# Layer-0 projections of a recurrent two-layer model: batch loop unrolled, GpSimd and ScalarE interleave two tensors, VectorE's normalisation split around the rotary products

## The chip, the cores and the metric

The kernel runs on one core of one Trainium2 chip. The metric is the device time of one execution in microseconds. The engines are named as in the profile: PE (TensorE), DVE (VectorE), ACT (ScalarE), POOL (GpSimd) and SP (SyncE, which here only issues transfers).

## The reference

Two layers on x of 8 sequences of 512 tokens and 256 features. Layer 0 is `x + s * silu(f)`, where s and f are two causal attentions of 16 heads on the normalised x. Only their projections matter here:

```python
xn = _layernorm(x)
kv_d, q_d = xn @ w_kv_d, xn @ w_q_d                # 256 -> 32 each
k_p, q_p, v = kv_d @ w_k_u, q_d @ w_q_u, kv_d @ w_v_u
k_r, q_r = rope(xn @ w_rope_k), rope(q_d @ w_rope_q)
q, k = concat(q_p, q_r), concat(k_p, k_r)          # attention of s
# attention of f: q, k and v are products of xn with (scaled) columns of Wa
```

`rope(x)` is x times a cosine table plus x with its halves exchanged times a sine table. Layer 1 is a segment-wise linear attention with memory and a routed spline network; it takes most of the time, from about 1280 us on, and the change does not touch it.

## The kernel before, in words

The program is a row of blocks, one behind the other, with a barrier of all engines between them: load_layer0 (weights, to 24 us), project_layer0 (this document's subject, 24 to 325 us), attend_layer0, gate_layer0 and recur_layer1. In each block every engine has its own written-out stream of instructions, and semaphores tie them together; the order on an engine is the order of its code, nothing plans it.

project_layer0 goes through the 8 sequences ("batches") and writes, for each of four tensors (0 and 1: q and k of the attention, rotary; 2 and 3: q and k of ffn), three bfloat16 parts (high, middle, low, whose sum is the float32 value) to DRAM, and the values v of both attentions. by_pairs (L151) runs a function over the batches: two written out, a hardware loop over turns of two (L157), two written out.

One batch, by engine:

- **PE** (L498 on): products q_f and k_f of ffn (L504 to L507) into PSUM banks 4 to 7; q_a and q_b for the rotary q into banks 0 to 3 (L512); kr_a, k_a and kr_b for the rotary k into banks 4 to 7 (L519); the attention's values into banks 0 and 1 (L527) once DVE has read the first rotary product (rope_terms, L526); the turning (transposing) of the next batch's xn into banks 4 and 5 (turn_x, L471 to L474) once DVE has read the second (L530); the values of ffn into banks 2 and 3 (L532); the latent product of the next batch (L534). All products are recorded at L466.
- **DVE** (L441): `normalise` for the next batch: bn_stats (L429), bn_aggr (L433), then, when POOL has the inverse deviation, the scaling of x to xn (L438, four instructions). Then, for q and for k, four multiplications of PSUM with the tables into rc (L454) and rs (L455). rc and rs have one buffer, so each set waits until POOL has summed the one before (L452).
- **POOL** (L349): inverse deviation of the next batch (L345, L347); then for tensors 2, 3, 0, 1 in this order (ORDER, L298): for 0 and 1 the sum full = rc + rs (L356), then rest = full - high (L359), then low = rest - middle (L361).
- **ACT** (L408): copies the ffn products from PSUM to full (L411); splits three tensors one after the other, for each high = bfloat16(full) (L387) and middle = bfloat16(rest) (L389), the middle waiting for POOL's rest; copies the attention's values (L399), the turned x (L371), the values of ffn, the latent product (L375); then splits the fourth tensor. A split waits until the tensor's stores of the batch before have landed (L386).
- **SP** (L311): waits for the next batch's xn and loads the x after it into the one x buffer (L304), then issues 24 stores of parts (L323), each behind its part's semaphore, and two stores of values (L326).

The core of POOL's and DVE's batch:

```python
for n, tensor in enumerate(ORDER):        # POOL, ORDER = (2, 3, 0, 1)
    if tensor < 2:
        full[tensor] = rc + rs            # L356, after rope_terms
    rest[tensor] = full - part_high       # L359, after ACT's high
    part_low = rest - part_middle         # L361, after ACT's middle
```

Of the kernel before, what the change touches and what calls it, by code (L numbers as in the profile page):

```python
# [11 lines left out]
ALU = mybir.AluOpType  # L12
# [3 lines left out]
P = 128  # L16
B, S, HID = 8, 512, 256
# [80 lines left out]
def wait_apart(eng, sem, value, seen):  # L98

    eng.wait_ge(sem, value)  # L100
    eng.sem_inc(seen, 1)
# [36 lines left out]
PAR = 2  # L138
# [12 lines left out]
def by_pairs(eng, first, step):  # L151

    if first:
        first(0, 0)
    for p in range(PAR):
        step(0, p, False)
    with eng.Fori(1, B // PAR - 1) as turn:  # L157
        for p in range(PAR):
            step(turn, p, False)
    for p in range(PAR):  # L160
        step(B // PAR - 1, p, p == PAR - 1)
# [103 lines left out]
def project_layer0(nc, ps, seen, w, cst, col, A, parts_dram, v_dram):  # L265
# [3 lines left out]
    with ExitStack() as ctx:  # L269
# [9 lines left out]
        rc = t.sb("p_rc", [P, NHALF, S])  # L279
        rs = t.sb("p_rs", [P, NHALF, S])  # L280
# [55 lines left out]
        def _(pool):  # L336
# [11 lines left out]

            def batch(turn, p, last):  # L349
                if not last:  # L350
                    inv_std(turn, p + 1)
                for n, tensor in enumerate(ORDER):
                    if tensor < 2:

                        wait_apart(pool, rope_terms, upto(turn, p, 2, tensor + 1), seen)
                        nc.gpsimd.tensor_tensor(full[tensor][:, :, :], rc[:, :, :], rs[:, :, :], ALU.add).then_inc(rope_full, 1)  # L356

                    wait_apart(pool, hi_ready, upto(turn, p, 4, n + 1), seen)
                    nc.gpsimd.tensor_tensor(rest[tensor][:, :, :], full[tensor][:, :, :], part[tensor][:, 0, :, :], ALU.subtract).then_inc(rest_ready, 1)  # L359
                    wait_apart(pool, mid_ready, upto(turn, p, 4, n + 1), seen)  # L360
                    nc.gpsimd.tensor_tensor(part[tensor][:, 2, :, :], rest[tensor][:, :, :], part[tensor][:, 1, :, :], ALU.subtract).then_inc(lo_ready, 1)  # L361
# [4 lines left out]
        def _(act):  # L366
# [10 lines left out]
            def split(turn, p, n):  # L377
# [9 lines left out]
                nc.scalar.activation(part[tensor][:, 0, :, :], full[tensor][:, :, :], ACT.Copy).then_inc(hi_ready, 1)  # L387
                act.wait_ge(rest_ready, upto(turn, p, 4, n + 1))
# [19 lines left out]
            def batch(turn, p, last):  # L408
# [16 lines left out]
        def _(dve):  # L425
            def normalise(turn, p):
# [7 lines left out]
                last.then_inc(var_ready, 1)  # L434
                dve.wait_ge(var_ready, upto(turn, p, 1, 1))
# [4 lines left out]

            def batch(turn, p, last):  # L441
# [5 lines left out]
                for n in range(2):  # L447
                    at = 4 * n
                    dve.wait_ge(rope_psum, upto(turn, p, 2, n + 1))
                    if n or not (early(turn) and p == 0):  # L450

                        dve.wait_ge(rope_full, upto(turn, p, 2, n))  # L452
                    for f in range(NHALF):
                        nc.vector.tensor_tensor(rc[:, f, :], ps[:, at + f, :], cst[:, slice(*col["rope_c"])], ALU.mult)  # L454
                        done = nc.vector.tensor_tensor(rs[:, f, :], ps[:, at + 2 + f, :], cst[:, slice(*col["rope_s"])], ALU.mult)  # L455
                    done.then_inc(rope_terms, 1)
# [1573 lines left out]
```

## Time and profile before

| what | value |
|---|---|
| median of 3 runs | 2940.64 us (2938.78 to 2940.98) |
| the profiled execution: its time | 2939.83 us |
| its span | 2938.0 us |
| projections of layer 0 | about 24 to 325 us |
| mean granted TensorE clock over the span | 0.943 |

The chain that ended last follows the whole program, and the projections are a tenth of it, so the page's shares say little about them: the stage is read from views cut to its window. In the timeline a row is a start, a duration and a group of like instructions; in brackets stands how long the engine was idle before and what ended that. The granted clock of TensorE has two levels, 2.4 GHz (1.0) and 1.2 GHz (0.5); a matmul of 512 float32 columns starts every 0.43 us at the first and every 0.85 us at the second.

### The profile page before, as it was taken

The numbers are of one execution on the slowest core, as the hardware profiler recorded it, in microseconds if no ns is written. First come the engines' busy times: TensorE is split into PE (matmuls) and PEld (weight loads), VectorE is DVE, ScalarE is ACT, GpSimd is POOL, SyncE is SP. The second block draws the span as 40 slices with busy tenths as digits, with TensorE's granted clock in tenths as the row PEclk, the third lists the DMA queues.
The fourth block names the chain that finished last, engine by engine and source line by source line (L and its number), as shares of the span: only waits on it lengthen the run. The fifth ranks groups of instructions, "written<-read, shape, count | busy, mean of one in ns | idle before, by whom it ended". The sixth has DMA issues, their size and how long they took to land.

```text
span 2938.0 us, 50136 instructions
## 1 busy us (share of the span) xinstructions
PE 2532.6 (86%) x17636; PEld 1886.8 (64%) x17636; DVE 2005.3 (68%) x6442; ACT 1576.8 (54%) x2853; POOL 804.3 (27%) x891
## 2 busy tenths in 40 slices
PE   4988499999999444459999999999999999999998
PEld 2444143433334233347888888898888888888887
DVE  3222477777777348868888887676767676767675
ACT  1444277777777412236556555555555555555553
POOL 3666346531121165411111111111111111111111
PEclk9899699999999776679999999999999999999999
DMA  2444455543332264240111120101110102010100
GB/s 84 135 138 143 135 173 181 187 148 116 109 110 79 81 219 174 91 160 21 56 63 41 61 97 33 40 21 40 64 39 23 39 23 82 23 39 23 39 12 10
DMA packets 137540, 246.16 MB, mean 84 GB/s; under 512 B 23504, under 2 KB 96720, under 8 KB 132176
## 3 DMA queue, kind: packets, MB, share of 16 engines
q1 hardware_dynamic: 123344, 215.18, 22.4%
q0 software_dynamic: 13952, 27.82, 3.1%
q8 instruction: 142, 2.33, 0.3%
q14 instruction: 102, 0.84, 0.1%
HBM read 158.42 MB, written 84.49 MB: 83 GB/s over the span
## 4 chain that ended last, share of the span: by engine, by line
PE 45%; DVE 7%; ACT 3%; issue 2%; DMA 0%; SPq 0%; POOL 0%; DVEq 0%; POOLq 0%
PE ps L1441 10%; PE ps L1532 7%; PE ps L1515 6%; PE ps L1503 6%; PE ps L1427 5%; PE ps L1492 4%; PE ps L1474 2%; PE ps L1522 2%; PE ps L1483 2%; DVE m_delta L1766 1%; PE ps L1463 1%; ACT m_at L1634 1%; DVE m_mem L1775 1%; ACT m_kn L1622 1%; ACT m_eq L1614 0%
## 5 line engine op out<-in xcount | busy, mean ns | idle before, releaser
L786 DVE CUSTOM_DVE_ANT_0 a_masked<-ps,a_behind 128x128 bf16<-128x128 f32 (+3 forms) x1024 | 446.8, 488 | 140.6 <-PE ps L672 139.3
L1441 PE MATMUL ps<-m_xT,m_wqk 128*128 128x512 f32 x1536 | 420.6, 410 | 11.1 <-DVE m_own L1940 10.4
L758 ACT ACTIVATE a_p<-ps 128x1024 f32<-128x1024 f32 (+2 forms) x384 | 338.2, 882 | 150.6 <-PE ps L697 148.9
L1393 POOL TENSOR_TENSOR m_pr<-m_near,m_prec 128x512 f32<-128x512 f32 x128 | 133.8, 1046 | 805.3 <-DVE m_prec L1740 805.3
L1642 ACT ACTIVATE m_am<-ps,m_rd 64x128 f32<-64x128 f32 x896 | 263.2, 356 | 91.1 <-DVE m_rd L1761 88.5
L1441 PEld LDWEIGHTS ps<-m_xT,m_wqk 128*128 128x128 f32 x1536 | 270.9, 189 | 57.7 <-DVE m_own L1940 10.7
L672 PE MATMUL ps<-a_k,a_q 96*128 96x128 bf16 (+3 forms) x1024 | 233.2, 310 | 85.8 <-DVE a_rowmax L786 46.5
L1775 DVE TENSOR_TENSOR m_mem<-m_mem,ps 128x258 f32<-128x258 f32 x448 | 184.5, 423 | 124.2 <-PE ps L1515 118.4
L1515 PEld LDWEIGHTS ps<-m_delta,m_kn 128*128 128x128 f32 x1792 | 235.2, 190 | 40.9 <-DVE m_delta L1766 13.0
L1515 PE MATMUL ps<-m_delta,m_kn 128*128 128x129 f32 x1792 | 240.8, 276 | 16.8 <-ACT m_am L1642 12.7
L1503 PE MATMUL ps<-m_mem,m_sg 128*128 128x129 f32 x1792 | 239.7, 276 | 12.7 <-DVE m_mem L1775 12.5
L1532 PE MATMUL ps<-m_wo,m_at 128*128 128x256 f32 x1024 | 244.2, 392 | 2.1 <-DVE m_at L1783 2.1
L1766 DVE SCALAR_TENSOR_TENSOR m_delta<-ps,m_rd,m_v 64x128 f32<-64x128 f32 x768 | 236.3, 348 | 13.5
L617 POOL DMA_DIRECT2D outs<-a_o x256 | 129.1, 511 | 424.1 <-ACT a_o L745 412.1
L672 PEld LDWEIGHTS ps<-a_k,a_q 96*128 96x128 bf16 x1024 | 67.3, 98 | 271.4 <-DVE a_rowmax L786 225.6
L1389 POOL COPY m_sg<-m_sk 128x512 f32<-128x512 f32 x128 | 81.8, 639 | 569.4 <-DVE m_sk L1721 569.4
L1532 PEld LDWEIGHTS ps<-m_wo,m_at 128*128 128x128 f32 x1024 | 232.0, 307 | 2.3 <-issue 2.3
L1503 PEld LDWEIGHTS ps<-m_mem,m_sg 128*128 128x128 f32 x1792 | 217.9, 191 | 17.7 <-DVE m_mem L1775 17.2
L694 PE MATMUL ps<-a_q,a_k 108*128 108x512 bf16 (+3 forms) x1024 | 226.7, 301 | 1.3 <-ACT a_p L758 1.3
L1634 ACT ACTIVATE m_at<-ps,m_share 128x512 f32<-128x512 f32 x128 | 88.1, 688 | 227.9 <-PE ps L1492 227.9
L1427 PE MATMUL ps<-m_wv,m_xT 128*128 128x512 f32 x768 | 194.4, 401 | 0.0
L710 PE MATMUL ps<-a_p,a_v 128*17 128x512 f32 (+3 forms) x2048 | 187.0, 438 | 2.4 <-ACT a_o L745 2.4
(248 smaller groups left out, 4688.0 us busy)
## 6 DMA issues: line engine op xcount, KB each, us to landing
m_xT<-xt_dram SPq DMA_DIRECT2D x32, 1024.0 KB, 5.1
parts<-p_part SPq DMA_DIRECT2D x192, 128.0 KB
a_q<-parts SPq DMA_DIRECT2D x64, 192.0 KB
a_k<-parts SPq DMA_DIRECT2D x64, 192.0 KB
values<-p_v SPq DMA_DIRECT2D x16, 544.0 KB, 4.8
a_v<-values SPq DMA_DIRECT2D x64, 136.0 KB
outs<-a_o POOLq DMA_DIRECT2D x256, 34.0 KB
a_q<-parts SPq DMA_DIRECT2D x64, 128.0 KB
```

The lines of the kernel that those rows point to most:

```text
L672: last = nc.tensor.matmul(ps[:, bank, h * wide:(h + 1) * wide], qs[slot][0:STACK, h0 + h, k * P:(k + 1) * P], ks[slot][0:STACK, h0 + h, 0: ...
L694: nc.tensor.matmul(ps[:, bank, h * wide:(h + 1) * wide], ks[slot][0:STACK + MROWS, h0 + lo + h, k * P:(k + 1) * P], qs[slot][0:STACK + MRO ...
L758: nc.scalar.activation(pt[u % 2][:, h0:h0 + n, START[k]:START[k + 1]], src, ACT.Exp, scale=float(HD) ** -0.5).then_inc(exp_done, 1)
L786: last = nc.vector.tensor_tensor_reduce(masked[:, to:to + wide], ps[:, 4 + at % 2, h * wide:(h + 1) * wide], behind[:, S - wide:S], 1.0, - ...
L1427: last = nc.tensor.matmul(out, lhsT, rhs, start=(i == 0), stop=(i == len(pairs) - 1))
L1441: last = nc.tensor.matmul(ps[:, bank, :], weights, x, start=(c == 0 and n == 0), stop=(c == KC - 1 and n == 2))
L1503: last = nc.tensor.matmul(region(0, WB)[:, h, :], sg[n.par][h][:, s // 2, 2 * (s % 2):2 * (s % 2) + 2, :].rearrange("p a c -> p (a c)"), m ...
L1515: last = nc.tensor.matmul(region(0, WB)[:, h, :], kn[n.par][:, h, s // 2, :], delta[s % 2][:, h, :], start=True, stop=True)
L1532: last = nc.tensor.matmul(ps[:, 4, 0:HID], heads[:, :, i], wo[:, i, :], start=(i == 0), stop=(i == NJ - 1))
L1642: last = nc.scalar.activation(am[n.par][half, s // 2, h, :], region(0, DK, half)[:, h, :], ACT.Copy, scale=rd[half, h:h + 1])
L1766: last = nc.vector.scalar_tensor_tensor(delta[s % 2][half, h, 0:DK], region(0, DK, half)[:, h, :], rd[half, h:h + 1], v[n.par][half, s // ...
L1775: nc.vector.tensor_tensor(mem[:, hs, :], mem[:, hs, :], region(0, WB)[:, hs, :], ALU.subtract).then_inc(mem_ready, 1)
```

## The change

In by_pairs the hardware loop is replaced by writing out all eight batches. rc and rs get two buffers each, one per rotary product. POOL's and ACT's streams are reordered so that they go back and forth between two tensors. DVE's normalise is split: the moments of the next batch stand ahead of the first rotary product, the scaling between the first and the second. The waits on rope_full move to the sums of the batch before. PE's and SP's code is unchanged.

```diff
-    for p in range(PAR):
-        step(0, p, False)
-    with eng.Fori(1, B // PAR - 1) as turn:
-        for p in range(PAR):
-            step(turn, p, False)
-    for p in range(PAR):
-        step(B // PAR - 1, p, p == PAR - 1)
+    for b in range(B):
+        step(b // PAR, b % PAR, b == B - 1)
...
-        rc = t.sb("p_rc", [P, NHALF, S])
-        rs = t.sb("p_rs", [P, NHALF, S])
+        rc, rs = ([t.sb(f"p_{name}{n}", [P, NHALF, S]) for n in range(2)] for name in ("rc", "rs"))
...
             def batch(turn, p, last):
+                take_hi(turn, p, 0)
                 if not last:
                     inv_std(turn, p + 1)
-                for n, tensor in enumerate(ORDER):
...
+                take_hi(turn, p, 1)
+                take_mid(turn, p, 0)
+                add(turn, p, 0)
+                take_mid(turn, p, 1)
+                take_hi(turn, p, 2)
+                add(turn, p, 1)
+                take_mid(turn, p, 2)
+                take_hi(turn, p, 3)
+                take_mid(turn, p, 3)
...
                     nc.scalar.activation(full[2 + n][:, :, :], ps[:, 4 + 2 * n:6 + 2 * n, :], ACT.Copy).then_inc(ffn_full, 1)
-                for n in range(3):
-                    split(turn, p, n)
+                    split_hi(turn, p, n)
+                split_mid(turn, p, 0)
+                split_mid(turn, p, 1)
+                split_hi(turn, p, 2)
                 take_v(turn, p, ATTN)
+                split_mid(turn, p, 2)
                 if not last:
                     take_x(turn, p + 1)
+                split_hi(turn, p, 3)
                 take_v(turn, p, FFN)
                 if not last:
                     take_d(turn, p + 1)
-                split(turn, p, 3)
+                split_mid(turn, p, 3)
...
+            def rope(turn, p, n):
+                at = 4 * n
+                dve.wait_ge(rope_psum, upto(turn, p, 2, n + 1))
+                if not (early(turn) and p == 0):
+
+                    dve.wait_ge(rope_full, upto(turn, p, 2, n - 1))
+                for f in range(NHALF):
+                    nc.vector.tensor_tensor(rc[n][:, f, :], ps[:, at + f, :], cst[:, slice(*col["rope_c"])], ALU.mult)
+                    done = nc.vector.tensor_tensor(rs[n][:, f, :], ps[:, at + 2 + f, :], cst[:, slice(*col["rope_s"])], ALU.mult)
+                done.then_inc(rope_terms, 1)
+
             def batch(turn, p, last):
                 if not last:
+                    moments(turn, p + 1)
+                rope(turn, p, 0)
+                if not last:
 
                     dve.wait_ge(xt_psum, upto(turn, p, 1, 1))
-                    normalise(turn, p + 1)
...
+                    scale(turn, p + 1)
+                rope(turn, p, 1)
```

On POOL, `take_hi(n)` is the rest of the n-th tensor of ORDER, `take_mid(n)` its low part, `add(n)` the sum of rotary product n, each with the waits it had before. `split_hi` and `split_mid` are the two halves of ACT's old split, `moments` and `scale` those of DVE's normalise.

## Rows read from the trace of the kernel before

**Rows 1.** the page: span of the profiled execution.

```profile
span 2938.0 us, 50136 instructions
```

**Rows 2.** waits, 41 to 325 us: who waited for whom, us in total, times, longest.

```profile
...
DVE p_rc L454 <- POOL p_full L356: 69.3, 8, 9.4
...
PE ps L474 <- DVE p_rs L455: 24.3, 7, 4.5
...
```

**Rows 3.** PE in order of time: start us, us, what; idle before and its releaser.

```profile
...
41.12 4.17 PE L466 MATMUL ps<-p_xT,w_q_f 128*128 128x512 f32 x8
...
135.97 1.09 PE L474 MATMUL ps<-cst,p_xn 128*128 128x128 f32 x8 [1.14 <-DVE p_rs L455]
...
142.31 3.70 PE L466 MATMUL ps<-p_xT,w_q_f 128*128 128x512 f32 x8
145.85 3.60 PE L466 MATMUL ps<-p_xT,w_k_f 128*128 128x512 f32 x8
149.38 1.12 PE L466 MATMUL ps<-p_dT,w_q_a 32*128 32x512 f32 x2
...
161.31 1.99 PE L466 MATMUL ps<-w_v_a,p_dT 32*128 32x256 f32 x8
167.78 1.97 PE L474 MATMUL ps<-cst,p_xn 128*128 128x128 f32 x8 [4.47 <-DVE p_rs L455]
...
176.07 3.70 PE L466 MATMUL ps<-p_xT,w_q_f 128*128 128x512 f32 x8
...
278.11 3.70 PE L466 MATMUL ps<-p_xT,w_q_f 128*128 128x512 f32 x8
...
```

**Rows 4.** DVE in order of time.

```profile
...
31.65 1.38 DVE L438 TENSOR_SCALAR p_xn<-p_x,p_mv,p_rstd 128x256 f32<-128x256 f32 x4 [1.83 <-POOL p_rstd L347]
...
151.18 3.19 DVE L438 TENSOR_SCALAR p_xn<-p_x,p_mv,p_rstd 128x256 f32<-128x256 f32 x4 [12.04 <-POOL p_rstd L347]
...
165.16 0.69 DVE L454 TENSOR_TENSOR p_rc<-ps,cst 128x512 f32<-128x512 f32 x1 [8.40 <-POOL p_full L356]
...
166.96 0.68 DVE L455 TENSOR_TENSOR p_rs<-ps,cst 128x512 f32<-128x512 f32 x1
...
288.90 0.69 DVE L454 TENSOR_TENSOR p_rc<-ps,cst 128x512 f32<-128x512 f32 x1 [19.51 <-PE ps L466]
...
```

**Rows 5.** ACT in order of time.

```profile
...
149.48 1.02 ACT L411 ACTIVATE p_full<-ps 128x1024 f32<-128x1024 f32 x1 [1.22 <-PE ps L466]
150.40 1.05 ACT L387 ACTIVATE p_part<-p_full 128x1024 bf16<-128x1024 f32 x1
...
```

**Rows 6.** POOL in order of time.

```profile
...
149.62 0.22 POOL L345 TENSOR_SCALAR p_rstd<-p_mv 128x4 f32<-128x4 f32 x1
150.03 1.04 POOL L347 TENSOR_TENSOR p_rstd<-p_rstd,p_power 128x4 f32<-128x4 f32 x1 [0.18 <-POOL p_rstd L345]
151.63 2.27 POOL L359 TENSOR_TENSOR p_rest<-p_full,p_part 128x1024 f32<-128x1024 f32 x1 [0.56 <-ACT p_part L387]
155.16 2.13 POOL L361 TENSOR_TENSOR p_part<-p_rest,p_part 128x1024 bf16<-128x1024 f32 x1 [1.27 <-ACT p_part L389]
...
162.71 2.34 POOL L356 TENSOR_TENSOR p_full<-p_rc,p_rs 128x1024 f32<-128x1024 f32 x1
...
```

**Rows 7.** a later stage: lines L934 (POOL) and L1148 (DVE), ns min/median/max.

```profile
...
L934 POOL TENSOR_TENSOR g_oT<-g_oT,g_sum x2: 2425/2878/3332, 1150.7 to 1154.0; 128x1024 f32<-128x1024 f32 x2
...
1151.90 2.32 DVE L1148 TENSOR_SCALAR g_pen<-g_pack 128x256 f32<-128x256 f32 x1
...
L1148 DVE TENSOR_SCALAR g_pen<-g_pack x8: 293/1304/2324, 1095.6 to 1269.0; 128x256 f32<-128x256 f32 x8
...
```

**Rows 8.** POOL, its last instruction of the projections.

```profile
...
314.45 2.12 POOL L361 TENSOR_TENSOR p_part<-p_rest,p_part 128x1024 bf16<-128x1024 f32 x1 [1.27 <-ACT p_part L389]
...
```

**Rows 9.** SP queue: issues of L323 (ns), and landing of L304 loads.

```profile
...
L323 SPq DMA_DIRECT2D parts<-p_part x192: 588/606/1426, 50.8 to 317.2; - x192
...
DMA to landing us min/median/max: 3.6/3.9/5.0
...
```

More of the change, by code:

```diff
@@ L347, in inv_std, with add, take_hi, take_mid @@
                 nc.gpsimd.tensor_tensor(rstd[:, :], rstd[:, :], power[:, :], ALU.pow).then_inc(rstd_ready, 1)
+            def add(turn, p, tensor):
+                wait_apart(pool, rope_terms, upto(turn, p, 2, tensor + 1), seen)
+                nc.gpsimd.tensor_tensor(full[tensor][:, :, :], rc[tensor][:, :, :], rs[tensor][:, :, :], ALU.add).then_inc(rope_full, 1)
+            def take_hi(turn, p, n):
+                tensor = ORDER[n]
+                wait_apart(pool, hi_ready, upto(turn, p, 4, n + 1), seen)
+                nc.gpsimd.tensor_tensor(rest[tensor][:, :, :], full[tensor][:, :, :], part[tensor][:, 0, :, :], ALU.subtract).then_inc(rest_ready, 1)
+            def take_mid(turn, p, n):
+                tensor = ORDER[n]
+                wait_apart(pool, mid_ready, upto(turn, p, 4, n + 1), seen)
+                nc.gpsimd.tensor_tensor(part[tensor][:, 2, :, :], rest[tensor][:, :, :], part[tensor][:, 1, :, :], ALU.subtract).then_inc(lo_ready, 1)
             def batch(turn, p, last):
+                take_hi(turn, p, 0)
                 if not last:
                     inv_std(turn, p + 1)
-                for n, tensor in enumerate(ORDER):
[L353 to L361, printed above, removed]
+                take_hi(turn, p, 1)
[7 more added lines that the diff above has]
+                take_mid(turn, p, 3)
             by_pairs(pool, inv_std, batch)
@@ L375, in take_d, with split_hi @@
                 nc.scalar.activation(dT[p % PAR][:, :], ps[0:2 * LAT, 6, :], ACT.Copy).then_inc(d_ready, 1)
-            def split(turn, p, n):
+            def split_hi(turn, p, n):
                 tensor = ORDER[n]
@@ L387, in split, with split_mid @@
                 nc.scalar.activation(part[tensor][:, 0, :, :], full[tensor][:, :, :], ACT.Copy).then_inc(hi_ready, 1)
+            def split_mid(turn, p, n):
+                tensor = ORDER[n]
                 act.wait_ge(rest_ready, upto(turn, p, 4, n + 1))
@@ L425, in _, with moments @@
         def _(dve):
-            def normalise(turn, p):
+            def moments(turn, p):
                 dve.wait_ge(x_in, upto(turn, p, 16, 16))
@@ L434, in normalise, with scale @@
                 last.then_inc(var_ready, 1)
+            def scale(turn, p):
                 dve.wait_ge(var_ready, upto(turn, p, 1, 1))
@@ L439, in normalise @@
                 last.then_inc(xn_ready, 1)
+            def normalise(turn, p):
+                moments(turn, p)
+                scale(turn, p)
+            def rope(turn, p, n):
[7 more added lines that the diff above has]
+                done.then_inc(rope_terms, 1)
             def batch(turn, p, last):
                 if not last:
+                    moments(turn, p + 1)
+                rope(turn, p, 0)
+                if not last:
                     dve.wait_ge(xt_psum, upto(turn, p, 1, 1))
-                    normalise(turn, p + 1)
[L447 to L456, printed above, removed]
+                    scale(turn, p + 1)
+                rope(turn, p, 1)
             by_pairs(dve, normalise, batch)
```

## The prediction

> **What bounds the kernel now.** I read four things in turn. The page gives the span of the profiled execution, 2938.0 us [rows 1]; its own time is 2939.83 us, and the median of the three runs is 0.8 us above that. The change touches only the projections of layer 0, from about 24 to 325 us, so the question is what ends last there, batch by batch. The waits of that stretch name it [rows 2]: PE stands before the turning of x (L474) for DVE's second rotary product (L455), 24.3 us in 7 batches, and DVE stands before that product (L454) for POOL's sum (L356), 69.3 us.
>
> PE in order of time shows one batch [rows 3]. Let T be the start of its first product (w_q_f): T = 142.31. The second (w_k_f) starts at T+3.54, the rotary ones of q at T+7.07, the attention's values at T+19.00, the turning of x of the next batch at T+25.47, and the next batch's w_q_f at T+33.76. The first batch starts at 41.12 and the last at 278.11: 236.99 us over 7, a mean period of 33.86. The turning comes about 25.5 after T, so 8.4 are left for the turning, the values of ffn and the latent product. Where PE had stood only 1.14 us these took 6.34 (135.97 to 142.31); where it had stood 4.47 they took 8.29 (167.78 to 176.07), and a single turning of eight transposes 1.97 us instead of 1.09: the levels of 1.2 and 2.4 GHz. So 2 us of the 8.4 are a price of the idle time.
>
> DVE in order of time says why PE stands [rows 4]. The second rotary product starts at 165.16 (T+22.85), though PE had finished its inputs at about T+19.1, because rc and rs have one buffer and POOL's sum of the first product (162.71, 2.34 us [rows 6]) was late: POOL did that sum only after both splits of tensors 2 and 3. The product's four instructions end at 166.96+0.68, and PE starts 0.14 later.
>
> **The change, part by part.** *Second rc and rs buffers.* The second rotary product no longer waits for this batch's first sum. It could start at T+19.1 and take 2.48 (165.16 to 167.64 [rows 4]); with 0.14 to PE that is T+21.75 instead of T+25.47, if DVE is free.
>
> *The order of DVE.* The moments of the next batch go ahead of the first product, their scaling between the two products. The scaling (L438, four instructions) thus must end before the second product, where before it ended ahead of the first. So its time counts. The first product starts at T+10.79, as in the last batch where nothing stands ahead of it (288.90, T = 278.11 [rows 4]), and ends at T+13.3. Then the scaling: 1.38 us where POOL is idle (31.65), 3.19 where one POOL instruction lies beside it (151.18, and POOL's 151.63 with 2.27 [rows 4, 6]).
>
> *The order of POOL and ACT.* ACT copies bank pair 4, 5 at T+3.64 (0.10 behind the product's end, as 149.48 against 149.38 [rows 3, 5]) and splits at once (0.92 later, 1.05 long), so POOL starts its first rest at T+5.8 and ends it at T+7.9 (2.12 by itself). The inverse deviation takes 1.5 (149.62 to 151.07 [rows 6]): T+9.4. Then POOL has no more to wait for: rest of tensor 3 to T+11.5, lo of tensor 2 (2.13) to 13.6, the first rotary sum (2.34) to 15.9, lo of tensor 3 to 18.0, rest of tensor 0 to 20.1. ACT's middle parts lie beside them (1.05 each, between POOL's ends). POOL runs without a gap from T+9.4 to T+20.1, and the scaling is issued at T+13.3, into the middle.
>
> *What the scaling costs there.* The trace of before never has it beside several POOL instructions in a row, so I bound it. Low end: 3.19, done at T+16.5, before T+19.1, so it costs nothing. High end: it gets nothing until POOL pauses at T+20.1, and ends at T+21.5. In between lies a later stage in which both engines have work queued [rows 7]: a DVE instruction (L1148) of 0.29 by itself took 2.32, from 1151.90 to 1154.22. POOL's instruction of that time (1150.74, 3.33 long) ended at 1154.07, and the next one, queued right behind it, was 2.43 long. So DVE waited for one POOL instruction, took its turn 0.15 behind its end, and the next POOL instruction followed. That is the nearest row: turn by turn. By it the four instructions end behind four POOL ends: T+13.8, 16.2, 18.5 and 20.8 (each DVE turn puts some 0.15 on POOL). The second product then ends at T+23.2 and the turning starts at T+23.35.
> The Trainium skill, page "SBUF — State Buffer", section "Who interferes with whom", says that a tensor_scalar in a two-port mode and a GpSimd instruction exclude each other for a whole instruction: "Whoever issues first gets the shared pair for the whole instruction; the other fully blocks". The trace agrees, with 2.32 against 0.29; the page gives no order of turns among several waiting.
>
> *What follows the second product.* POOL's second sum (T+23.3 to 25.7), lo and rest of the last tensors go over into the next batch until about T'+4, before its first rest at T'+5.8; nothing waits for them. ACT's copy of x follows the turning, before the latent product needs it; between them lie the 16 products of the values.
>
> *SP.* Its load of x waits for xn, now done at T+20.8 instead of 12.1, and this batch's 24 stores are queued behind it. An issue takes 0.606 [rows 9]: 14.5 us, so they are out by about T+37, with waits. ACT's next first split at T'+4.6, about T+36, needs only the first six, issued by T+25. A load lands in 3.9 [rows 9], in time for the moments behind the second product. I take SP at zero; its cover is some 6 us of slack.
>
> *Unrolling.* The period inside the loop is 33.76, the mean with the batches outside it 33.86 [rows 3]; so zero, between a gain of 1 us and a loss of 1 us for more code to fetch.
>
> *The last batch.* It has no scaling. POOL: first rest to T+7.9, then (no inverse deviation) 9.3 to 20.0 without a gap, from ACT's second split on (150.40+1.05 is T+9.1 [rows 5], 0.2 to POOL), second sum from T+21.7 (product end T+19.1+2.48, plus 0.1) to 24.1, lo, rest to 28.3, ACT 1.05, lo to T+31.7. Before it ended at 314.45+2.12 = 316.57 [rows 8], T+38.46. That takes 6.8 us off the stage's end. What follows the barrier is unchanged.
>
> **Sum.** Turning 25.47 to 23.35: 2.12 less in each of 7 batches, 14.8. The 8.4 behind it stays: PE still stands some 2.5 us, for which I take the price of the drop in full. With the tail 6.8: 21.6 us. 2939.83 less 21.6 is 2918.2; plus 0.8 for the median, 2919.0.
>
> **Rivals.** *(a) The scaling costs only 3.19.* Turning at T+21.75: 3.7 times 7 is 26; PE stands 0.85 us instead of 4.47, so the clock holds in part, as behind the 1.14 of [rows 3], while drops elsewhere in a batch, which the wait hid, now show; I put the two at nothing together. With the tail, 33 us: 2908. For it: DVE has four instructions ready, and in [rows 4, 6] only one of four was held up. Against: there POOL had one instruction, here five in a row. Chance 0.2.
> *(b) DVE gets no turn while POOL has work queued.* Scaling done T+21.5, turning T+24.1: 1.35 times 7 plus 6.8 is 16: 2925. Here also belongs a worse clock: were every stretch behind the turning 9.0 instead of 8.4, the sum would lose 4. The rule of the Trainium skill's same page and section, taken as "the engine that is already running keeps the port", gives this case. Against it stands [rows 7]. Chance 0.2.
> *(c) Slower: SP's queue becomes the ring.* xn of this batch, load of the next x, six stores, their landing, first split of the next batch, rest, inverse deviation, scaling, xn. The first split is held when the sixth store lands later than T'+4.6; each microsecond beyond goes into every batch. Six are issued by T+25, T'+4.6 is T+36, so a store would have to land 11 us behind its issue to cost anything, and 14 to 15 to eat the 2.1 per batch and the tail; at 20 us the kernel is 7 times 9, less 22, so 41 us slower: 2981. Against: loads land in 3.6 to 5.0 [rows 9]. The stores' landing itself isn't shown. Chance 0.04.
> *(d) The change does not reach the path.* PE's turning would stay at T+25.5 by another wait (xn, or ACT's copies), and only the tail's 6.8 or less be won: 2934 to 2941. Chance 0.06.
>
> **Numbers.** My forecast has 0.5, so the time is 2919. The range of 8 in 10 reaches over (a) and (b): 2905 to 2929. A measurement of this kernel can tell about 0.2%, 5.9 us. Faster by more than that: the forecast, (a), (b), and part of (d), 0.91; within: the rest of (d), 0.05; slower: (c), 0.04.
>
> **What would show it.** In the changed profile: the scaling's four instructions (L438 before) long, with a mean near 1.9 us in place of 0.75, each ending just behind a POOL end; the second product starting at T+20.8; the turning at T+23.35; the wait of PE on DVE at some 2.5 us per batch; no wait of DVE's product for POOL's sum; the last POOL instruction 31.7 behind the last T. A mean of 0.8 for the scaling and a turning near T+21.8 is (a); scaling done only at T+21.5 with POOL unbroken is (b); ACT waiting for stores before a split is (c). I am wrong altogether if the turning stays at T+25.5, or if the stage's end moves by less than 10 us.

## The result, and the profile after

The changed kernel takes 2912.29 us (median of 5 runs, 2909.31 to 2914.14) against 2940.98 for the kernel before in the same job: ratio 0.990, with a 95% interval of 0.9887 to 0.9914. The profiled execution took 2914.14 us, with a mean granted clock of 0.948 where the one before had 0.943. So the gain is 28.7 us by the medians and 25.7 by the profiled executions, 2939.83 less 2914.14. The forecast was 2919.0, from a sum of 21.6 that was taken off the profiled execution.

| | before | after |
|---|---|---|
| median, us | 2940.98 | 2912.29 |
| profiled execution, us | 2939.83 | 2914.14 |
| first product of the first and of the last batch, us | 41.12, 278.11 | 41.11, 259.90 |
| turning of x behind T, mean of 7 batches | 25.48 | 23.43 |
| from the turning to the next T, mean of 7 | 8.37 | 7.83 |
| end of POOL behind the last T | 38.46 | 31.68 |

The page of the changed kernel gives the span that answers to [rows 1]:

```profile
span 2912.3 us, 49849 instructions
```

PE in order of time shows the batch with T = 167.55 (the columns are those of [rows 3]; L492 is a product, L500 a turning):

```profile
167.55 3.70 PE L492 MATMUL ps<-p_xT,w_q_f 128*128 128x512 f32 x8
171.08 3.60 PE L492 MATMUL ps<-p_xT,w_k_f 128*128 128x512 f32 x8
...
186.55 1.99 PE L492 MATMUL ps<-w_v_a,p_dT 32*128 32x256 f32 x8
190.52 1.97 PE L500 MATMUL ps<-cst,p_xn 128*128 128x128 f32 x8 [1.98 <-DVE p_rs L471]
192.28 4.31 PE L492 MATMUL ps<-w_v_f,p_xT 128*128 128x256 f32 x16
196.51 1.93 PE L492 MATMUL ps<-p_xT,w_d 128*64 128x512 f32 x4
198.37 3.70 PE L492 MATMUL ps<-p_xT,w_q_f 128*128 128x512 f32 x8
...
259.90 3.70 PE L492 MATMUL ps<-p_xT,w_q_f 128*128 128x512 f32 x8
```

The second product starts at T+3.53 and the values end near T+21, as before. PE then stands 1.98 us instead of 4.47, and the turning starts at T+22.97. From there to the next T it is 7.85. The last batch starts at 259.90, 18.21 before the 278.11 of [rows 3].

DVE in order of time in the same batch (L470 and L471 are the rotary product, L456 the scaling):

```profile
178.34 0.69 DVE L470 TENSOR_TENSOR p_rc<-ps,cst 128x512 f32<-128x512 f32 x1 [15.35 <-PE ps L492]
...
180.75 7.32 DVE L456 TENSOR_SCALAR p_xn<-p_x,p_mv,p_rstd 128x256 f32<-128x256 f32 x4
187.99 0.68 DVE L470 TENSOR_TENSOR p_rc<-ps,cst 128x512 f32<-128x512 f32 x1
...
189.79 0.67 DVE L471 TENSOR_TENSOR p_rs<-ps,cst 128x512 f32<-128x512 f32 x1
192.00 1.41 DVE L445 BATCH_NORM_STATS2 p_stats<-p_x 128x6 f32<-128x256 f32 x4 [1.54 <-DMA p_x<-in_x]
```

and POOL (L356 takes the lo part, L346 is the sum, L351 the rest), with its last instruction of the stage:

```profile
179.17 2.13 POOL L356 TENSOR_TENSOR p_part<-p_rest,p_part 128x1024 bf16<-128x1024 f32 x1
181.26 2.39 POOL L346 TENSOR_TENSOR p_full<-p_rc,p_rs 128x1024 f32<-128x1024 f32 x1
183.61 2.18 POOL L356 TENSOR_TENSOR p_part<-p_rest,p_part 128x1024 bf16<-128x1024 f32 x1
185.75 2.17 POOL L351 TENSOR_TENSOR p_rest<-p_full,p_part 128x1024 f32<-128x1024 f32 x1
190.64 2.36 POOL L346 TENSOR_TENSOR p_full<-p_rc,p_rs 128x1024 f32<-128x1024 f32 x1 [2.72 <-DVE p_rs L471]
...
289.46 2.12 POOL L356 TENSOR_TENSOR p_part<-p_rest,p_part 128x1024 bf16<-128x1024 f32 x1 [1.27 <-ACT p_part L401]
```

Here the main reading of the case stands. DVE comes to the scaling at the end of the first product, 180.83 (its last instruction starts at 180.15 and takes 0.68). The four instructions take 7.32 us together, to 188.07. Views of narrow windows show them one by one:

```profile
180.75 0.71 DVE L456 TENSOR_SCALAR p_xn<-p_x,p_mv,p_rstd 128x256 f32<-128x256 f32 x1
181.37 2.43 DVE L456 TENSOR_SCALAR p_xn<-p_x,p_mv,p_rstd 128x256 f32<-128x256 f32 x1
183.72 2.22 DVE L456 TENSOR_SCALAR p_xn<-p_x,p_mv,p_rstd 128x256 f32<-128x256 f32 x1
185.86 2.21 DVE L456 TENSOR_SCALAR p_xn<-p_x,p_mv,p_rstd 128x256 f32<-128x256 f32 x1
```

They end at 181.46, 183.80, 185.94 and 188.07 (start plus duration). POOL's instructions of that time end at 181.30, 183.65, 185.79 and 187.92: each of DVE's four ends some 0.15 behind one of them. The distances between DVE's ends follow POOL's lengths: 2.34 across the longer sum, 2.14 and 2.13 across the two others. They hardly hold up POOL: its two instructions of L356 take 2.13 and 2.18, the L346 one 2.39 where the later one takes 2.36. Not every DVE instruction pays: the rotary product's four, which read PSUM, take 0.68 to 0.69 beside POOL's instructions from 177.08 to 181.30, and 0.67 to 0.68 from 187.99 on, where POOL stands. The second product follows the scaling at once. Its last instruction ends at 190.46, 0.06 before the turning. POOL's last instruction ends at 291.58, T+31.68; before it was 316.57, T+38.46 [rows 8].

The next row groups all 32 scaling instructions of the stage. The same line before, L438, had a mean of 747 ns. The forecast was a mean near 1.9 us for those inside the batches. The row shows 1695 ns, but it also holds the first scaling of the stage, which had no POOL beside it; cut to 41 to 300 us the view has the other 28, with a mean of 1879 ns:

```profile
L456 DVE TENSOR_SCALAR p_xn<-p_x,p_mv,p_rstd 128x256 f32<-128x256 f32 x32 | 52.3, 1695 | 1.8 <-POOL p_rstd L341 1.8
```

The waits between 41 and 300 us, which answer to [rows 2] (who waited for whom, us in total, times, longest):

```profile
DVE p_rc L470 <- PE ps L492: 132.3, 10, 18.6
...
POOL p_full L346 <- DVE p_rs L471: 22.7, 9, 4.6
...
PE ps L500 <- DVE p_rs L471: 12.5, 7, 2.0
...
DVE p_stats L445 <- DMA p_x<-in_x: 9.4, 5, 2.9
```

DVE's product no longer appears as waiting for POOL's sum. PE's wait for the second product is 12.5 us instead of 24.3. DVE now waits 9.4 us for the load of x, which SP issues later. The prediction had the load in time for these moments. The miss costs nothing: in the batch shown they begin at 192.00, T+24.45, and POOL uses them only 8 us into the next batch. ACT waits for no store in this list.

### The profile page after: what moved, and what is told of

Read it like the earlier page. It is cut to its first block, busy times and chain, and to the rows that moved or that the text cites. A ratio compares the mean times of both kernels' runs of the same rounds, so it can differ in the third digit from the quotient of the medians.

```text
span 2912.3 us, 49849 instructions
## 1 busy us (share of the span) xinstructions
PE 2526.9 (87%) x17636; PEld 1883.8 (65%) x17636; DVE 2034.3 (70%) x6442; ACT 1578.0 (54%) x2853; POOL 801.7 (28%) x891
## 3 DMA queue, kind: packets, MB, share of 16 engines
q8 instruction: 143, 2.34, 0.3%
## 4 chain that ended last, share of the span: by engine, by line
PE 45%; DVE 7%; ACT 3%; issue 2%; DMA 0%; POOL 0%; SPq 0%; DVEq 0%; POOLq 0%
PE ps L1467 10%; PE ps L1558 7%; PE ps L1541 6%; PE ps L1529 6%; PE ps L1453 5%; PE ps L1518 4%; PE ps L1500 2%; PE ps L1548 2%; PE ps L1509 2%; DVE m_delta L1792 1%; PE ps L1489 1%; ACT m_at L1660 1%; DVE m_mem L1801 1%; ACT m_kn L1648 1%; ACT m_eq L1640 0%
## 5 line engine op out<-in xcount | busy, mean ns | idle before, releaser
L1541 PE MATMUL ps<-m_delta,m_kn 128*128 128x129 f32 x1792 | 241.3, 277 | 16.5 <-ACT m_am L1668 12.6
```

The costliest lines, as they stand in the source:

```text
L1541: last = nc.tensor.matmul(region(0, WB)[:, h, :], kn[n.par][:, h, s // 2, :], delta[s % 2][:, h, :], start=True, stop=True)
```

## Experiments

In the edits T is again the start of w_q_f, and "behind" is the time from the turning to the next T. "Before" is the median of the kernel before in the same job: 2941.62 for the first four, 2942.20 for the fifth and sixth, 2941.09 for the seventh to ninth, 2940.88 for the last three.

**1. The loop unrolled, nothing else.**

```diff
...
-    with eng.Fori(1, B // PAR - 1) as turn:
...
+    for b in range(B):
+        step(b // PAR, b % PAR, b == B - 1)
```

> The kernel before with the batch loop written out and nothing else changed. My theory puts the whole gain on the order of the work: the last w_q_f starts at 278 us as before, the turning of x at T+25.5, the time is within 3 us of the kernel before. Rival: the hardware loop itself costs something at its turns (registers, branches, dynamic addresses on SP); then the four loop batches get shorter and the time falls by 5 us or more.

Measured: 2938.39 (10 runs, 2938.03 to 2943.86), ratio 0.9994, 0.9984 to 1.0003. The turning stands at T+25.39, the last T at 277.31, POOL ends at T+38.47. The median is 3.2 us below that of before, where at most 3 were expected, but the interval of the ratio takes in 1. Unrolling is worth nothing that can be told; the gain is in the other parts.

**2. The whole change with one buffer for rc and one for rs.** The second product waits for this batch's first sum again.

```diff
-        rc, rs = ([t.sb(f"p_{name}{n}", [P, NHALF, S]) for n in range(2)] for name in ("rc", "rs"))
+        rc, rs = ([t.sb(f"p_{name}", [P, NHALF, S])] * 2 for name in ("rc", "rs"))
...
-                if not (early(turn) and p == 0):
+                if n or not (early(turn) and p == 0):
...
-                    dve.wait_ge(rope_full, upto(turn, p, 2, n - 1))
+                    dve.wait_ge(rope_full, upto(turn, p, 2, n))
```

> The changed kernel with a single rc and a single rs again (the wait for the sum of the product before stands again). My theory: in the new order POOL's first sum ends at about T+16, before the second product's inputs at T+19 and before the scaling is through at T+20.4, so the wait is over when DVE comes to it: turning at T+22.97 as in the changed kernel, time within 3 us of it. Rival: the second buffers carry the gain; then the turning goes back towards T+25.5 and the time rises by 15 us or more.

Measured: 2911.65 (4 runs, 2911.53 to 2911.86), ratio 0.9893, 0.9875 to 0.991. The turning is at T+22.97 in the usual batch, as with two buffers. With the scaling between the products, POOL's first sum ends while DVE is still scaling, so it finds rc free either way. In this order the second buffers buy nothing.

**3. The scaling ahead of the first product, the rest as changed.**

```diff
                 if not last:
                     moments(turn, p + 1)
-                rope(turn, p, 0)
-                if not last:
                     dve.wait_ge(xt_psum, upto(turn, p, 1, 1))
                     scale(turn, p + 1)
+                rope(turn, p, 0)
                 rope(turn, p, 1)
```

> The changed kernel with the scaling ahead of the first rotary product instead of between the two. Turn by turn at the port, the scaling is issued at T+9.4, meets two POOL instructions (rest of tensor 3, low of tensor 2), and then POOL itself waits for the first product; the scaling ends near T+14.2, the products run T+14.2 to 16.7 and T+19.1 to 21.6, the turning starts at T+21.75 instead of T+22.97. 1.2 us times 7 is 8.5 us, and PE stands about 0.8 us instead of 2.0, so the clock falls less often: 7 to 16 us faster than the changed kernel. Rival: POOL becomes the path, because its first sum moves from T+13.6 to T+16.7 and every later one with it; then ACT's copy of x comes late, the latent product waits for it, and nothing is won, or up to 10 us lost.

Measured: 2900.27 (4 runs, 2898.33 to 2903.93), ratio 0.9858, 0.9839 to 0.9877. DVE in the batch with T = 72.71:

```profile
82.42 4.89 DVE L456 TENSOR_SCALAR p_xn<-p_x,p_mv,p_rstd 128x256 f32<-128x256 f32 x4 [15.96 <-POOL p_rstd L341]
...
91.82 0.69 DVE L470 TENSOR_TENSOR p_rc<-ps,cst 128x512 f32<-128x512 f32 x1 [2.12 <-PE ps L491]
```

and POOL beside it:

```profile
82.25 2.12 POOL L351 TENSOR_TENSOR p_rest<-p_full,p_part 128x1024 f32<-128x1024 f32 x1
84.33 2.17 POOL L356 TENSOR_TENSOR p_part<-p_rest,p_part 128x1024 bf16<-128x1024 f32 x1
89.88 2.34 POOL L346 TENSOR_TENSOR p_full<-p_rc,p_rs 128x1024 f32<-128x1024 f32 x1 [3.37 <-DVE p_rs L471]
```

The scaling starts at T+9.71 and takes 4.89. POOL has only two instructions then, ending at 84.37 and 86.50. After them it must wait for the very product that DVE does next (3.37 idle). A narrow window shows the last two of DVE's four:

```profile
86.58 0.73 DVE L456 TENSOR_SCALAR p_xn<-p_x,p_mv,p_rstd 128x256 f32<-128x256 f32 x2
```

Its first two end 0.15 and 0.17 behind POOL's two, at 84.52 and 86.67 (they start at 82.42 and 84.45 and take 2.10 and 2.22), and the last two take 0.73 together, without a wait: the alternation ends when the other engine runs dry. DVE now stands before the second product for PE's inputs (2.12) and the turning is at T+21.65, the value that the prediction gave for a free DVE (21.75). PE idles 0.66, and behind the turning stand 6.34 in four batches and 8.02 in three. So the place of the scaling in DVE's order costs 1.32 in a usual batch, and with the clock some 12 us by the medians, within the 7 to 16 expected. With the scaling ahead, the other parts would have won that much more.

**4. Two scalings of 512 columns instead of four of 256.** The place is that of the change. The kernel leaves out the scaling of blocks 1 and 3 by their own moments; those of blocks 0 and 2 are used for them.

```diff
-                for k in range(NBLK):
-                    last = nc.vector.tensor_scalar(xn[:, k, :], x[:, k, :], mv[:, k, 0:1], rstd[:, k:k + 1], ALU.subtract, ALU.mult)
+                for k in range(0, NBLK, 2):
+                    last = nc.vector.tensor_scalar(xn[:, k:k + 2, :], x[:, k:k + 2, :], mv[:, k, 0:1], rstd[:, k:k + 1], ALU.subtract, ALU.mult)
```

> The changed kernel with two scaling instructions of 512 columns in place of four of 256 (each with the mean and deviation of its first block: the part left out is the scaling of blocks 1 and 3 by their own moments). Same bytes, half the instructions. Turn by turn: one POOL instruction waited for per instruction, the scaling ends near T+16.8 instead of T+20.4, the turning starts at T+21.75, 8 us faster or more. Rival: the port is shared by bytes, so two wide instructions take as long as four narrow ones (7.3 us), and the turning stays at T+22.97. Second rival: DVE gets nothing until POOL pauses; then the scaling ends at T+20 whatever its instruction count.

Measured: 2897.61 (one run). DVE's scaling in the batch with T = 72.41, and POOL's instructions there:

```profile
85.61 3.32 DVE L456 TENSOR_SCALAR p_xn<-p_x,p_mv,p_rstd 128x512 f32<-128x512 f32 x2
```

```profile
84.03 2.13 POOL L356 TENSOR_TENSOR p_part<-p_rest,p_part 128x1024 bf16<-128x1024 f32 x1
86.13 2.52 POOL L346 TENSOR_TENSOR p_full<-p_rc,p_rs 128x1024 f32<-128x1024 f32 x1
88.61 2.31 POOL L356 TENSOR_TENSOR p_part<-p_rest,p_part 128x1024 bf16<-128x1024 f32 x1
90.88 2.12 POOL L351 TENSOR_TENSOR p_rest<-p_full,p_part 128x1024 f32<-128x1024 f32 x1
```

The same number of elements takes 3.32 instead of 7.32, and ends at 88.93 (T+16.5). POOL's first two of the rows end at 86.16 and 88.65, and the second DVE instruction ends 0.28 behind the second. So the price goes by the instruction, each waiting for one of POOL's, and not by the bytes. Two turns fewer are 4.0 us, 2.0 each, close to POOL's 2.13 to 2.18. The turning is at T+21.65, as in experiment 3.

**5. Second rc and rs buffers in the kernel before, nothing else.**

```diff
-        rc = t.sb("p_rc", [P, NHALF, S])
-        rs = t.sb("p_rs", [P, NHALF, S])
+        rc, rs = ([t.sb(f"p_{name}{n}", [P, NHALF, S]) for n in range(2)] for name in ("rc", "rs"))
...
-                        nc.gpsimd.tensor_tensor(full[tensor][:, :, :], rc[:, :, :], rs[:, :, :], ALU.add).then_inc(rope_full, 1)
+                        nc.gpsimd.tensor_tensor(full[tensor][:, :, :], rc[tensor][:, :, :], rs[tensor][:, :, :], ALU.add).then_inc(rope_full, 1)
...
-                        dve.wait_ge(rope_full, upto(turn, p, 2, n))
+                        dve.wait_ge(rope_full, upto(turn, p, 2, n - 1))
...
```

> The kernel before with second rc and rs buffers and nothing else changed: loop, POOL's, ACT's and DVE's order as before. My theory: the second product starts at T+19.1 and the turning at T+21.75, but ACT's copy of the turned x is behind the middle part of tensor 0, which POOL's old order gives only at T+26, so the latent product waits until about T+29.5; the period falls from 33.9 to 31.5 to 32.5, the tail stays at 38.5 behind the last T: 2926 to 2932. Rival: the buffers alone carry all of the per-batch gain; then the period is 31.3 or less and the time 2918 to 2920. Other rival: the wait only moves to ACT and nothing is won.

Measured: 2925.29 (median of 6 runs, 2924.57 to 2936.73), ratio 0.995, 0.9936 to 0.9965, so the buffers alone win 16.9 us in the old order. The turning comes at T+21.66 to T+23.65, in the mean 22.77 and so earlier than the changed kernel's 23.43, but part of it is lost behind it. PE in the batch with T = 72.78:

```profile
94.44 1.09 PE L473 MATMUL ps<-cst,p_xn 128*128 128x128 f32 x8 [0.66 <-DVE p_rs L454]
95.36 3.62 PE L465 MATMUL ps<-w_v_f,p_xT 128*128 128x256 f32 x16
102.07 2.52 PE L465 MATMUL ps<-p_xT,w_d 128*64 128x512 f32 x4 [3.09 <-ACT p_xT L370]
```

PE stands 3.09 us before the latent product for ACT's copy of x (L370), which ACT reaches late:

```profile
98.96 1.06 ACT L388 ACTIVATE p_part<-p_rest 128x1024 bf16<-128x1024 f32 x1 [2.34 <-POOL p_rest L358]
99.92 1.19 ACT L398 ACTIVATE p_v<-ps 128x256 f32<-128x256 f32 x4
100.97 1.05 ACT L370 ACTIVATE p_xT<-ps 128x1024 f32<-128x1024 f32 x1
```

In the old order ACT waits 2.34 for POOL's rest in the middle of a split (the first of these rows), and the copy of x is queued behind it. That is the wait that takes the place of the one removed; it reaches 3.09. The tail is unchanged (T+38.45). This kernel's last T, 262.87, is within 3 us of the changed one's, and its tail is 6.8 us longer: of the 11.7 us between the two profiled executions (2925.84 and 2914.14) the tail has more than half.

**6. The scaling behind the second product.**

```diff
                 rope(turn, p, 0)
+                rope(turn, p, 1)
                 if not last:
                     dve.wait_ge(xt_psum, upto(turn, p, 1, 1))
                     scale(turn, p + 1)
-                rope(turn, p, 1)
```

> The changed kernel with the scaling behind the second rotary product. Now it starts at T+21.6 together with POOL's second sum. Turn by turn: one scaling instruction, the sum, one, the low part, then two in a row because POOL has to wait for ACT: done near T+26.9, turning at T+27, some 30 us slower than the changed kernel (2935 to 2948). If a scaling costs its 3.2 us wherever it meets POOL, the turning is at T+24.9 and the time 2924 to 2930. If it were without contention, 1.4 us, T+23.1 and no change.

Measured: 2949.41 (one run), 7.2 above the kernel before. In the batch with T = 76.04:

```profile
97.55 5.21 DVE L456 TENSOR_SCALAR p_xn<-p_x,p_mv,p_rstd 128x256 f32<-128x256 f32 x4
```

```profile
97.81 2.34 POOL L346 TENSOR_TENSOR p_full<-p_rc,p_rs 128x1024 f32<-128x1024 f32 x1 [1.54 <-DVE p_rs L471]
100.11 2.17 POOL L356 TENSOR_TENSOR p_part<-p_rest,p_part 128x1024 bf16<-128x1024 f32 x1
```

The turning is at T+26.86 in five batches and at T+28.52 and T+30.21 in two, where the clock fell already in the rotary products (the values there start at T+20.66 and T+22.35 instead of T+19.00). The scaling is 5.21 long here: POOL has two instructions, as in experiment 3. The place of the turning agrees with 26.9; the time is slightly above what was expected for it, by these two batches and the last, whose POOL ends at T+33.34.

**7. POOL's and ACT's new orders alone, unrolled, with DVE's order and buffers as before.**

```diff
                 if not last:
-                    moments(turn, p + 1)
-                rope(turn, p, 0)
-                if not last:
                     dve.wait_ge(xt_psum, upto(turn, p, 1, 1))
-                    scale(turn, p + 1)
+                    normalise(turn, p + 1)
+                rope(turn, p, 0)
                 rope(turn, p, 1)
```

The edit also has one rc and one rs, as in experiment 2.

> Only POOL's and ACT's new order (and the loop written out): DVE's order as before (moments and scaling ahead of both products), one rc and one rs. My theory from the run with the scaling first: the scaling is through at T+14.6, the first product at T+17.1, its sum at T+19.5; with one buffer the second product waits for that sum instead of its inputs at T+19.0, so the turning is at T+22.1 instead of T+21.65: 3 to 4 us slower than that run, 2901 to 2906, and still some 8 us faster than the full change. Rival: the second buffers or the early moments do matter in this order, and the time is at or above the changed kernel's 2912.

Measured: 2911.10 (4 runs: 2903.58, 2913.24, 2910.87, 2911.32), ratio 0.9899, 0.9883 to 0.9916. DVE's scaling and its second product, T = 72.15:

```profile
81.83 4.92 DVE L456 TENSOR_SCALAR p_xn<-p_x,p_mv,p_rstd 128x256 f32<-128x256 f32 x4 [13.50 <-POOL p_rstd L341]
...
91.77 0.69 DVE L470 TENSOR_TENSOR p_rc<-ps,cst 128x512 f32<-128x512 f32 x1 [2.63 <-POOL p_full L346]
```

DVE's second product still waits for POOL's sum (2.63), but the turning is at T+22.16, 0.8 before the changed kernel's, and PE idles 1.16. The time was expected at 2901 to 2906: the profiled execution, 2903.58, is inside, the median is not. So POOL's and ACT's interleaving by itself (with the unrolling, worth nothing by experiment 1) brings all that the whole change brings.

**8. Experiment 3, with half of the values of ffn ahead of the turning.** PE's wait can be filled: the values need nothing from DVE.

```diff
+                values(turn, p, FFN, range(0, 2))
                 if not last:
                     pe.wait_ge(rope_terms, upto(turn, p, 2, 2))
                     turn_x(turn, p + 1)
-                values(turn, p, FFN)
+                values(turn, p, FFN, range(2, NBLK))
```

> The scaling ahead of the first product, and on PE half of the values of ffn (8 of 16 products, 1.8 us) ahead of the turning. The 0.66 us in which PE stood before the turning are covered, and dense products stand between the attention's values and the transposes. The period loses 0.66 us (28.0 to 27.3), 4.6 us in all, and drops of the clock (three of seven batches at 8.02 instead of 6.34 behind the turning, 1.68 us each) become fewer: 5 to 10 us faster than the run with the scaling first. Rival: the copy of x by ACT now ends too late for the latent product, which then waits, and nothing is won.

Measured: 2890.22 (4 runs, 2889.79 to 2896.26), ratio 0.9825, 0.9809 to 0.9842. The turning is at T+22.75 with no wait before it, 4.86 behind it in most batches, of which 0.23 are a wait for ACT's copy of x; the period is 27.61.

**9. The same fill in the changed kernel.** The edit of experiment 8 alone.

> The changed kernel, its order on DVE unchanged, with the same half of the ffn values ahead of the turning. The turning stays at T+22.97, because DVE still ends its second product then, but the 1.98 us in which PE stood hold 1.8 us of products that no longer come behind it: from the turning to the next w_q_f 4.6 us at 2.4 GHz instead of 6.34, and the clock, which fell in six of seven batches, should hold in most. Period 27.5 to 28.5 instead of 31.26: 15 to 25 us faster than the changed kernel, within 4 us of the run with the scaling first and half of the values ahead. Rival: the port contention costs more than the wait, through POOL and ACT (late copy of x, late second sum), and less than 10 us are won.

Measured: 2891.15 (4 runs, 2887.78 to 2901.01), ratio 0.9836, 0.9813 to 0.986. PE in the batch with T = 125.54, up to its last product before the next T at 153.13:

```profile
144.54 1.99 PE L492 MATMUL ps<-w_v_a,p_dT 32*128 32x256 f32 x8
146.46 1.99 PE L492 MATMUL ps<-w_v_f,p_xT 128*128 128x256 f32 x8
148.52 1.09 PE L500 MATMUL ps<-cst,p_xn 128*128 128x128 f32 x8
149.44 1.89 PE L492 MATMUL ps<-w_v_f,p_xT 128*128 128x256 f32 x8
151.27 1.93 PE L492 MATMUL ps<-p_xT,w_d 128*64 128x512 f32 x4
```

The eight values fill the 1.98 us and end at 148.45; the turning starts at 148.52, T+22.98, with DVE's scaling still 7.32 long. It takes 1.09, not 1.97, and from it to the next T it is 4.61: the granted clock is 1.00 from 148.52 to 153.13. Both kernels with the fill are faster than both without it, by 50 us than the one before and by 21 to 22 than the changed one. With PE's wait filled, the port's price costs nothing, and experiments 8 and 9 can't be told apart.

**10 to 12. Three kernels again, in one job:** experiment 7, experiment 3, and the change itself, since experiment 7's single runs lay 10 us apart.

> The same kernel as in the run with POOL's and ACT's order alone, which had 2903.6 us in its profiled execution and 2911 in three others. The question is what differs. My theory: the order on the engines is the same in every execution (turning at T+22.16, PE standing 1.17 us), and the difference is how often the clock has fallen; this profile again shows T+22.16 in each undisturbed batch, and its time goes with the sum of the stretches behind the turning (6.34 at 2.4 GHz, 8.02 or more after a drop). Rival: in the slower executions another wait appears (a store, a load), and the turning is later than T+22.2 with the clock up.

> The run with the scaling first again, on the same chip as the other two: 2898 to 2904, turning at T+21.65. Against the kernel with POOL's and ACT's order alone the second buffers are worth 0.5 us a batch, 3.6 in all, by the order of the work; what is above that is the clock (PE stands 0.66 instead of 1.17 us).

> The full change again beside the other two, 2909 to 2914. If the order of DVE is what it gives away, both kernels that leave the scaling ahead of the products are faster: the one with second buffers by 9 us or more, the one without them by 2 to 8. If the one without is not faster than the change, the second buffers are needed beside DVE's old order.

Measured: experiment 7 again 2905.27 (2903.29 to 2909.79), ratio 0.9881, 0.9865 to 0.9898; experiment 3 again 2899.04 (2896.77 to 2900.25), ratio 0.9855, 0.9838 to 0.9871; the change again 2912.35 (2910.16 to 2918.01), ratio 0.9909, 0.9892 to 0.9925. The order of the last two is confirmed: 13 us by the medians, with intervals that don't meet. Experiment 7 lies between them, 1 and 7 us below the change in the two jobs. The intervals of the ratios overlap in both, though in the second job all four runs of experiment 7 (to 2909.79) are below all four of the change (from 2910.16). That DVE's new order costs something beside the old one is likely, then, but settled only for the comparison with experiment 3.

All profiled executions side by side (us):

| kernel | turning behind T, usual | PE idle before it | behind, sum of 7 | last T | tail |
|---|---|---|---|---|---|
| before | 25.47 | 4.47 | 58.6 | 278.11 | 38.46 |
| 5, buffers only | 21.7 to 23.7 | 0.66 to 0.73 | 62.4 | 262.87 | 38.45 |
| the change | 22.97 | 1.98 | 54.8 | 259.90 | 31.68 |
| 2, one buffer | 22.97 | 1.98 | 55.6 | 258.10 | 31.68 |
| 7, POOL and ACT only | 22.16 | 1.16 | 52.5 | 249.84 | 31.67 |
| 3, scaling first | 21.65 | 0.66 | 49.4 | 244.02 | 31.68 |
| 9, the change, filled | 22.98 | none | 32.2 | 237.30 | 31.68 |

(In experiment 9 eight of the values stand ahead of the turning, so its sum holds less work.)

## Why the prediction was right, and which term was off

**The bound** was read rightly. PE stood for the second product, that one for rc, and that for POOL's sum; experiments 5 and 7 cut this chain at two different places and each moves the turning forward (T+22.77 in the mean and T+22.16 in the usual batch, from 25.48).

**The scaling, turn by turn.** The value taken from [rows 7] held to 0.4 us. (The fourth end is 0.1 too late by the prediction's own terms: 20.1 and four times 0.15 are 20.7.) POOL's ends were forecast at T+13.8, 16.2, 18.5 and 20.8 and came at T+13.75, 16.10, 18.24 and 20.37. The turning came at T+22.97 instead of 23.35: a turn of DVE puts less on POOL than the 0.15 that I gave it, as POOL's 2.13, 2.39 and 2.18 against 2.12 to 2.36 show. The page "SBUF — State Buffer" of the Trainium skill, section "Who interferes with whom", has the two engines exclude each other for a whole instruction, whoever issued first; these rows agree. Rival (b) took this further than the section's words go, which speak of one instruction: that the engine that is running keeps the port over all that it has queued. It would have put the end of the scaling at T+21.5, and the four ends above, one behind each POOL end, contradict it. So does experiment 4, where the scaling ended at T+16.5 and POOL ran without a gap until T+20.6. Rival (a), a scaling of 3.19, falls by the 7.32 of the row; its turning, T+21.75, is what one gets by moving the scaling instead (T+21.65 in experiment 3).

**The turning, seven times.** 25.48 less 23.43 is 2.05, 14.4 us, where 14.8 stood in the sum. The first two batches came later than the others (T+24.14 and T+25.00), since the clock fell inside their rotary products: their values start at T+20.16 and T+22.35 instead of T+19.00, and the mean granted clock from 74.29 to 96.64 was 0.85.

**The term that was mis-sized** is "The 8.4 behind it stays: PE still stands some 2.5 us, for which I take the price of the drop in full." The stretch behind the turning took 7.83 in the mean, from 8.37: 3.8 us in seven batches. In the last five it was 7.77 to 8.02, 9.04 in the first, and 6.33 in the second, where PE had idled 0.66 only. So at 1.98 us of idle time the drop came each time, but its price above 6.34 was mostly 1.4 to 1.7, not 2. PE stood 1.98 us, not the 2.5 of the prediction. With these 3.8 us the seven periods make 18.2 of the 25.7 us.

**The tail.** 6.8 forecast, 6.78 measured. It belongs to POOL's and ACT's order: 31.67 in experiment 7, 38.45 in experiment 5, which has the old one. 18.2 and 6.8 are 25.0; 0.7 of the profiled difference is left and lies elsewhere in the kernel. The medians give 3.0 more than the profiled executions, since the profiled one after lies 1.85 above its median and the one before 1.15 below.

**Zeros.** Unrolling: nothing (experiment 1). SP's queue, rival (c): no wait of ACT for a store in the list. The load of x did come later than the prediction had it, at no cost. Second buffers: in the prediction they let the second product start at T+19.1; true of experiments 3 and 5, but in the changed order the scaling stands before the second product until T+20.5, and POOL's first sum, due at T+16.2 by the prediction's own list, frees a single buffer before that (experiment 2). So this step of the account was wrong, though the sum did not hang on it: the order of POOL and ACT carries what the prediction's words give to the buffers. Their worth with the scaling first is 0.5 us a batch in the turning, T+21.65 against T+22.16 (experiment 7, which also has the moments and the scaling together).

**What stays open.** Why single executions of experiment 7 lie up to 10 us apart: its two profiled executions have the same orders and the same turning, and their granted clocks are 0.951 and 0.948, its other runs' 0.946 to 0.949; the others left no trace. Experiments 4 and 6 have one run each. The length of POOL's instructions was not varied on purpose: that a turn costs DVE one POOL instruction rests on POOL's lengths of 2.1 to 2.5 us in these traces.

## What to carry to other kernels

Where DVE and POOL both have work queued, count a DVE instruction like this scaling at one whole POOL instruction, whatever its own length (the rotary products, which read PSUM, paid nothing): make few and wide ones, or put them where POOL is about to wait for DVE. If PE stands before a product whose inputs are late, look for independent products to put ahead of it: here they filled the wait, and with them DVE's order made no difference. A change of several parts should be taken apart: here the order of POOL and ACT brought all, the unrolling nothing, the second buffers nothing beside it (though 16.9 us in the old order), and the new place of the scaling gave back some 12 us.

## What the runs showed of the hardware

**The price per instruction.** Four scalings of 256 columns, 1.38 us where POOL is idle [rows 4], took 7.32 beside a full queue of POOL, and two of 512 columns took 3.32. The shortest and the median of L456 in the changed kernel are 402 and 2210 ns. POOL lost some 0.05 us to most of these turns. In [rows 6] it lost 0.15 (2.27 instead of 2.12), and most in experiment 4, where the sum took 2.52 instead of 2.34 and the next instruction 2.31 instead of 2.13, beside the wider scalings.

**The clock behind a short idle time.** The stretch from the turning to the next T takes 6.34 where PE kept 2.4 GHz and about 8.0 where it fell to 1.2 for a part. Two such stretches of experiment 3 (the window, its length, busy time of the engines, then the granted clock):

```profile
122.35:128.69 6.34, 6.34 (x28) 4.25 (x28) 1.64 (x8) 3.96 (x8) 6.34 (x3) 1.00 0.54 192
150.34:158.36 8.02, 8.02 (x28) 5.51 (x28) 1.64 (x8) 4.28 (x8) 8.02 (x4) 0.79 0.50 173
```

Over seven batches each, with 0.66 us of idle time it fell in three (experiment 3, and again in its repetition), with 1.16 in five (experiment 7, and its repetition, where one of the five had 0.66), and with 1.98 every time, in six batches of the change and in seven of its repetition. With the wait filled, two batches of seven of experiments 8 and 9 each still lost 1.2 to 1.8 us ahead of the values (T+20.17 to T+20.79 instead of T+19.00). The idle time does not decide alone: batches with 0.66 us come in either kind, and behind the 1.14 us of [rows 3] (135.97) the clock stayed at 1.00, in a batch whose rotary products had run partly at the lower level (0.85 from 110.50 to 132.85). Still, a few tenths of idle time less came with more than themselves: between experiments 7 and 3 the turning differs by 0.5 in a usual batch, and this stretch by 3.1 us over the seven on top. That the idle time causes the drop was not tested apart from these counts.
